# Gated cross-attention on one core: bulk loads and stores moved from ScalarE's DMA queue to SyncE's, and one gate product moved ahead of attention on TensorE

## The chip, the cores and the metric

The kernel runs on one core of a Trainium2 chip. The metric is the device time of one execution in microseconds (us). The five engines are TensorE (PE, with its weight loads as PEld), VectorE (DVE), ScalarE (ACT), GpSimd (POOL) and SyncE (SP). Each engine works through a list of its own in program order; engines and DMA transfers are tied together by semaphores. A DMA transfer is issued by an instruction in the list of SyncE or of ScalarE; these issues show in the trace as SPq and ACTq.

## What is computed

There are 32 batches; each has 112 rows of x (512 wide) and a memory of 375 keys (256 wide).

```python
memory_proj = memory @ W_mem.T                       # 375 x 512
attn = softmax(x @ memory_proj.T / sqrt(512))        # 112 x 375
memory_context = attn @ memory_proj                  # 112 x 512
gate = sigmoid(concat(x, memory_context) @ W_gate.T + b_gate)
fused = x + gate * memory_context
out = fused * rsqrt(mean(fused ** 2) + 1e-6) * norm_w
```

## The kernel before

All products are in float32r. Each operand is split into a high part (ScalarE writes it) and a low part (VectorE or GpSimd subtracts the high part from the raw data), and each product is three: high by high, high by low, low by high. The projection of the memory is folded: q = x W_mem (256 wide) goes against the raw memory for the scores, am = attn @ memory (256 wide) is what attention yields, and am goes through W_mem and through a folded gate weight afterwards.

The 32 batches form 4 groups of 8; a group has 896 rows, which are 7 tiles of 128. One pass of the loop `for s in range(OPENING, ENDING)` (s = 3 to 29), written once for each engine, is called step s here. The work of a step on TensorE (lines 532 to 549) is:

- score(s): the scores of batch s, 6 products.
- the q pieces that are due: where s mod 8 is 2 or 3, both halves of a unit of the group's rows stand here (`both` in the code); where it is 6 or 7, one half for the next group stands after attend.
- gate_x: x's share of the gate of a tile, 12 products, in the steps where `x_half_at(s)` names one. Before the change it stands ahead of attend(s-1) in a step without two q pieces, and behind it in a step with two.
- attend(s-1): am of the batch before, 9 products.
- gate_am(t) and context(t): am's share of the gate of tile t and its context, 6 products each, where `tile_at(s)` names a tile. They need am, turned, up to batch s-2.

Between score and attend the probabilities are turned: VectorE takes the maximum (L794), ScalarE the exponentials (exponentials, L606), VectorE transposes 32 x 32 blocks (turn_p, L800), SyncE moves the blocks with four DMAs of 48 KB (move_p, L273), ScalarE writes the high part (pT_high, L573) and VectorE the low part (pT_low, L781), one step later. In ScalarE's list pT_high(s-1) stands ahead of exponentials(s); in VectorE's list turn_p(s) stands ahead of pT_low(s-1). Between attend and gate_am the same happens to am: attended (L621), turn_am (L814), move_am with four DMAs of 32 KB (L280), amT_high (L573), amT_low (L781).

Loads and stores in the loop: the memory of a batch, both layouts in one transfer of 760 KB (load_mems, three buffers: batch n reuses the buffer of batch n - 3, so it waits for the low parts of that batch), a unit of the transposed x of the next group (load_xT, 672 KB or 448 KB, in the steps where s mod 8 is 2, 4 or 6), the rows of x of a tile (load_x, 256 KB, four buffers), and the store of a finished tile (256 KB, two buffers). Before the change they stand in ScalarE's list behind exponentials(s): load_mems(s + 2), load_xT, the store of the tile of step s-2, and behind the square of the tile of step s-1 load_x. SyncE's list holds only move_p(s) and move_am(s-1) in the loop:

```python
for s in range(OPENING, ENDING):          # SyncE, L335
    move_p(s)
    move_am(s - 1)
```

VectorE's order in a step (lines 923 to 945) is gate_context, maximum(s), fuse, turn_p(s), shares, pT_low(s-1), amT_low(s-2), norm, then the low parts of q and turn_am(s-1), then add_bias. GpSimd's (lines 1032 to 1039) is inverse_rms, the low parts of memT(s+1) and mem(s), and the low parts of a unit of xT where one is due.

Of the kernel before, what the change touches and what calls it, by code (L numbers as in the profile page):

```python
# [13 lines left out]
BATCHES, ROWS, D = 32, 112, 512  # L14
# [7 lines left out]
ALL_TILES = GROUPS * TILES  # L22
DC, EC = D // P, E // P
# [5 lines left out]
RAW = 3  # L29
UNITS = [(0, 336), (336, 336), (672, 224)]  # L30
N_UNITS = len(UNITS)
# [4 lines left out]
X_SLOTS = 4  # L36
# [4 lines left out]
LAST = ALL_TILES - 1  # L41
# [14 lines left out]
def tile_at(step):  # L56

    group, of = divmod(step - TILE_LAG, GROUP)
    return TILES * group + of if 0 <= group < GROUPS and of < TILES else None
# [7 lines left out]
def x_half_at(step):  # L67

    group, of = divmod(step - TILE_LAG, GROUP)
    return TILES * group + of + 2 if of > 0 else None  # L70
# [24 lines left out]
def x_load_at(step):  # L95

    group, of = divmod(step, GROUP)
    if of in (2, 4, 6) and group + 1 < GROUPS:
        return group + 1, of // 2 - 1
    return None  # L100


def build_gated_cross_attention(nc, x_d, xT_d, mems_d, first_d, wmT_d, wgT_d, b_d, nw_d, out_d):
    ctx = ExitStack()
    with ctx:
# [18 lines left out]
        xT_raw = sb("xT_raw", [P, DC * COLS])  # L124
# [124 lines left out]
        def _(sp):  # L249
            def load_xT(g, unit):  # L250
                c, n = UNITS[unit]
                if g > 1 or (g == 1 and unit > 0):
                    sp.wait_ge(xT_lo_ready, N_UNITS * (g - 1) + unit + 1)
                sp.dma_start(xT_raw[:, DC * c:DC * (c + n)],
                             xT_d[g, :, DC * c:DC * (c + n)]).then_inc(xT_loaded[unit], 16)
# [19 lines left out]
            def move_am(n):  # L275
                sp.wait_ge(blocks_am_ready, n + 1)
                if n >= 2:
                    sp.wait_ge(amT_lo_ready, n - 1)
                for q in range(Q):
                    sp.dma_start(amT_flat[n % 2][:, q], blocks_am_rows[n % 2][q]).then_inc(am_turned[n % 2], 16)  # L280

            def load_x(tile):
                sp.dma_start(x_rows[:, tile % X_SLOTS], x_d[tile]).then_inc(x_loaded[tile % X_SLOTS], 16)

            def store(tile):
                sp.wait_ge(y_ready, tile + 1)
                sp.dma_start(out_d[tile], y[:, tile % 2]).then_inc(y_stored[tile % 2], 16)

            def finish(tile):
                sp.wait_ge(h_ready, tile + 1)  # L290
                if tile + X_SLOTS < ALL_TILES:
# [37 lines left out]
            load_x(0)  # L329
            load_x(1)  # L330
            load_xT(1, 0)
            load_x(2)
            load_x(3)

            for s in range(OPENING, ENDING):  # L335
                move_p(s)
                move_am(s - 1)
            n = ENDING
            move_p(n)
            move_am(n - 1)  # L340
            move_p(n + 1)
            store(LAST - 5)
            finish(LAST - 4)
            move_am(n)
            move_am(n + 1)
# [12 lines left out]
        def _(pe):  # L358
# [67 lines left out]
            def gate_x(t, kinds=slice(0, 3)):  # L426
                if t == 1:
                    pe.wait_ge(wga_lo_ready, 1)
                if t >= 3:
                    pe.wait_ge(z_ready, t - 2)  # L430
                c = t % TILES * P
                for left, right in ((xT_hi, wgx_hi), (xT_hi, wgx_lo), (xT_lo, wgx_hi))[kinds]:
                    for i in range(DC):
                        mm = pe.matmul(gate_ps[t % 3][:], left[:, i, c:c + P], right[:, i],  # L434
                                       start=left is xT_hi and right is wgx_hi and i == 0, stop=False)
                if kinds.stop == 3:
                    mm.then_inc(gate_x_done, 1)
# [94 lines left out]
            for s in range(OPENING, ENDING):  # L532
                t = tile_at(s)
                both = len(q_pieces_at(s)) == EC
                score(s)
                if both:
                    for g, unit, half in q_pieces_at(s):
                        q_piece(g, unit, half)
                if x_half_at(s) is not None and not both:
                    gate_x(x_half_at(s))  # L540
                attend(s - 1)
                if x_half_at(s) is not None and both:
                    gate_x(x_half_at(s))
                if not both:
                    for g, unit, half in q_pieces_at(s):
                        q_piece(g, unit, half)
                if t is not None:
                    gate_am(t)
                    context(t)
# [21 lines left out]
        def _(act):  # L571
# [63 lines left out]
                act.wait_ge(z_ready, t + 1 + i)  # L635
                act.activation(z[:, t % 2, cols], z[:, t % 2, cols], ACT.Tanh, scale=0.5).then_inc(tanh_ready, 1)  # L636

            def load_x(tile):
                act.wait_ge(h_ready, tile - X_SLOTS + 1)
                act.dma_start(x_rows[:, tile % X_SLOTS], x_d[tile]).then_inc(x_loaded[tile % X_SLOTS], 16)  # L640

            def store(tile):
                act.wait_ge(y_ready, tile + 1)
                act.dma_start(out_d[tile], y[:, tile % 2]).then_inc(y_stored[tile % 2], 16)

            def load_mems(n):
                act.wait_ge(memT_lo_ready, n - RAW + 1)
                act.wait_ge(mem_lo_ready, n - RAW + 1)
                act.dma_start(raws[n % RAW], mems_d[n]).then_inc(mems_loaded[n % RAW], 16)

            def load_xT(g, unit):
                c, n = UNITS[unit]
                act.wait_ge(xT_lo_ready, N_UNITS * (g - 1) + unit + 1)
                act.dma_start(xT_raw[:, DC * c:DC * (c + n)],
                              xT_d[g, :, DC * c:DC * (c + n)]).then_inc(xT_loaded[unit], 16)

            half = DC // 2
            c, n = UNITS[0]
            act.wait_ge(first_loaded, 16)
# [58 lines left out]
            for s in range(OPENING, ENDING):  # L718
                t, before = tile_at(s), tile_at(s - 1)
                pT_high(s - 1)  # L720
                exponentials(s)
                if s + 2 < BATCHES:
                    load_mems(s + 2)
                if x_load_at(s) is not None:
                    load_xT(*x_load_at(s))
                if tile_at(s - 2) is not None:
                    store(tile_at(s - 2))
                if before is not None:
                    square(before)
                    if before + X_SLOTS < ALL_TILES:  # L730
                        load_x(before + X_SLOTS)
                amT_high(s - 2)
                split_memT(s + 1)
                if len(q_pieces_at(s)) == EC:
                    for g, unit, half in q_pieces_at(s):
                        q_high(g, unit, half)
                    split_mem(s)
                    attended(s - 1)
                else:
                    attended(s - 1)  # L740
                    split_mem(s)
                    for g, unit, half in q_pieces_at(s):
                        q_high(g, unit, half)
                if x_unit_at(s) is not None:
                    split_xT(*x_unit_at(s))
                if t is not None:
                    tanh(t)
# [358 lines left out]
```

## Time and profile before

| | |
|---|---|
| median of 3 runs | 302.57 us (302.42 to 304.87) |
| the profiled execution | 302.57 us, of which the span from first to last instruction is 300.8 us |
| granted TensorE clock, mean | 0.978 of 2.4 GHz |
| busy, share of the span | PE 93%, PEld 80%, POOL 63%, DVE 62%, ACT 58% |
| DMA queue of ScalarE (q10) | 37.63 MB, 39.6% of 16 DMA engines' span |
| DMA queue of SyncE (q1) | 23.47 MB, 27.1% |

Busy time counts instructions that compute; issuing a DMA is not counted. A high share of one engine does not yet say that it sets the time everywhere: a stretch has to be looked at by itself, for which a window gives the busy time of each engine in that stretch. In a timeline a row is a run of like instructions: its start, its length, the engine, the line, what it writes and reads, how many there were, and in brackets how long the engine was idle before it and what ended that.

### The profile page before, as it was taken

How to read it: one execution, taken by the hardware profiler on the slowest of the kernel's cores; microseconds unless marked ns; L12 is line 12 of the kernel's file. 1: busy time of each engine (PE TensorE's matmuls, PEld its weight loads, DVE VectorE, ACT ScalarE, POOL GpSimd, SP SyncE). 2: the span in 40 equal slices, each digit the busy share in tenths (PEclk: the TensorE clock that was granted, in tenths of full speed). 3: DMA queues.
4: the chain of work that ended last, by engine and by line, in shares of the span. 5: the costliest groups of instructions: out<-in, count | busy, mean ns of one | idle time of the engine just before them, and what ended most of it. 6: DMA issues, size and time to landing. Idle time of an engine off the chain costs nothing.

```text
span 300.8 us, 4880 instructions
## 1 busy us (share of the span) xinstructions
PE 279.7 (93%) x1479; PEld 241.1 (80%) x1479; DVE 187.6 (62%) x356; ACT 173.6 (58%) x363; POOL 188.6 (63%) x257
## 2 busy tenths in 40 slices
PE   7998939999999999999999999999999999989682
PEld 4977928889888998879888988879888998877561
DVE  4994735575566736675666646675666746666365
ACT  4764634655766745745766745755767755654232
POOL 1093704976686845976785945976785955675102
PEclk9999977999999999999999999999999999999798
DMA  7959585879757777778757677768757766642522
GB/s 276 422 180 325 141 280 152 253 215 277 209 145 205 225 206 241 209 219 260 213 171 229 186 200 226 222 208 266 213 171 222 198 174 195 171 120 44 143 79 78
DMA packets 52873, 61.41 MB, mean 204 GB/s; under 512 B 38640, under 2 KB 38896, under 8 KB 52592
## 3 DMA queue, kind: packets, MB, share of 16 engines
q10 hardware_dynamic: 11520, 37.63, 39.6%
q1 hardware_dynamic: 41328, 23.47, 27.1%
q8 instruction: 12, 0.20, 0.3%
q14 instruction: 13, 0.11, 0.1%
HBM read 43.25 MB, written 7.34 MB: 168 GB/s over the span
## 4 chain that ended last, share of the span: by engine, by line
PE 61%; DMA 11%; DVE 8%; SPq 7%; ACT 4%; POOL 4%; issue 2%; ACTq 1%; DVEq 0%; POOLq 0%
PE gate_ps L434 15%; DMA pT_raw<-blocks_p 9%; SPq L273 5%; PE ctx_ps L362 3%; PE gate_ps L362 3%; PE ctx_ps L364 3%; PE gate_ps L364 3%; PE gate_ps L369 3%; PE ctx_ps L369 3%; PE am_bank L369 3%; PE q_ps L369 3%; PE q_ps L362 3%; PE q_ps L364 3%; PE score_ps L362 3%; PE score_ps L369 3%; PE score_ps L364 3%
## 5 line engine op out<-in xcount | busy, mean ns | idle before, releaser
L992 POOL TENSOR_TENSOR memT_lo<-mems_raw,memT_hi 128x376 fp32r<-128x376 f32 x42 | 41.6, 1011 | 34.0 <-ACT memT_hi L573 34.0
L992 POOL TENSOR_TENSOR mem_lo<-mems_raw,mem_hi 128x256 fp32r<-128x256 f32 x66 | 48.4, 760 | 3.9 <-ACT mem_hi L573 3.9
L1017 POOL TENSOR_TENSOR guarded<-meansq,eps 128x1 f32<-128x1 f32 x27 | 7.1, 263 | 62.1 <-ACT work L631 62.1
L573 ACT ACTIVATE wgc_hi<-pT_raw 128x384 fp32r<-128x384 f32 x32 | 16.7, 523 | 41.9 <-DMA pT_raw<-blocks_p 41.9
L636 ACT ACTIVATE work<-work 128x512 f32<-128x512 f32 (+1 forms) x29 | 17.7, 615 | 24.9 <-DVE work L823 24.7
L830 DVE SCALAR_TENSOR_TENSOR ctx_ps<-work,ctx_ps 128x512 f32<-128x512 f32 x26 | 18.1, 696 | 19.8 <-ACT work L636 15.3
L992 POOL TENSOR_TENSOR xT_lo<-xT_raw,xT_hi 128x336 fp32r<-128x336 f32 (+1 forms) x36 | 29.8, 858 | 0.0
L434 PE MATMUL gate_ps<-wgx_hi,xT_lo 128*128 128x512 f32 x108 | 29.3, 394 | 0.0
L434 PE MATMUL gate_ps<-wgx_hi,xT_hi 128*128 128x512 f32 x108 | 29.3, 393 | 0.0
L434 PE MATMUL gate_ps<-wgx_lo,xT_hi 128*128 128x512 f32 x108 | 29.1, 391 | 0.0
L800 DVE STREAM_TRANSPOSE blocks_p<-probs 128x384 f32<-128x384 f32 x32 | 18.4, 576 | 12.9 <-ACT probs L606 11.0
L606 ACT ACTIVATE probs<-score_ps,shift 112x375 f32<-112x375 f32 x32 | 18.1, 566 | 13.8 <-DVE shift L794 13.8
L794 DVE TENSOR_REDUCE shift<-score_ps 112x1 f32<-112x375 f32 x32 | 17.5, 547 | 13.5 <-PE score_ps L369 13.2
L823 DVE TENSOR_TENSOR work<-gate_ps,b_gate 128x512 f32<-128x512 f32 (+1 forms) x29 | 19.3, 667 | 10.7 <-PE gate_ps L369 10.6
L847 DVE SCALAR_TENSOR_TENSOR work<-ctx_ps,rstd,norm_w 128x512 f32<-128x512 f32 x26 | 19.5, 750 | 8.6 <-POOL rstd L1019 8.3
L781 DVE TENSOR_TENSOR wgc_hi<-pT_raw,wgc_hi 128x384 fp32r<-128x384 f32 x32 | 20.2, 631 | 6.5 <-ACT wgc_hi L573 6.5
L434 PEld LDWEIGHTS gate_ps<-wgx_hi,xT_lo 128*128 128x128 f32 x108 | 20.6, 192 | 4.4
L434 PEld LDWEIGHTS gate_ps<-wgx_lo,xT_hi 128*128 128x128 f32 x108 | 20.3, 188 | 4.6
L992 POOL TENSOR_TENSOR memT_lo<-first_raw,memT_hi 128x376 fp32r<-128x376 f32 x20 | 20.7, 1052 | 5.0 <-ACT memT_hi L573 5.0
L992 POOL TENSOR_TENSOR mem_lo<-first_raw,mem_hi 128x256 fp32r<-128x256 f32 x30 | 23.1, 799 | 0.0
L781 DVE TENSOR_TENSOR amT_lo<-amT_raw,amT_hi 128x256 fp32r<-128x256 f32 x32 | 14.9, 465 | 13.1 <-ACT amT_hi L573 13.0
L362 PE MATMUL gate_ps<-wga_hi,amT_hi 128*128 128x512 f32 x56 | 18.3, 409 | 4.4 <-ACT amT_hi L573 4.4
(143 smaller groups left out, 703.8 us busy)
## 6 DMA issues: line engine op xcount, KB each, us to landing
mems_raw<-in_mems ACTq DMA_DIRECT2D x18, 760.0 KB, 4.8
first_raw<-in_mems ACTq DMA_DIRECT2D x9, 760.0 KB, 4.8
pT_raw<-blocks_p SPq DMA_DIRECT2D x128, 48.0 KB, 4.2
x_rows<-in_x ACTq DMA_DIRECT2D x23, 256.0 KB, 5.4
out<-work ACTq DMA_DIRECT2D x22, 256.0 KB, 5.2
amT_raw<-blocks_am SPq DMA_DIRECT2D x128, 32.0 KB, 2.5
xT_raw<-in_xT ACTq DMA_DIRECT2D x5, 672.0 KB, 6.0
mems_raw<-in_mems SPq DMA_DIRECT2D x2, 760.0 KB, 5.3
```

Of the source, the lines that this page charges most:

```text
L362: pe.matmul(out, l_hi, r_hi, start=first and i == 0, stop=False)
L364: pe.matmul(out, l_hi, r_lo, start=False, stop=False)
L369: mm = pe.matmul(out, l_lo, r_hi, start=False, stop=last and i == len(lefts) - 1)
L434: mm = pe.matmul(gate_ps[t % 3][:], left[:, i, c:c + P], right[:, i], start=left is xT_hi and right is wgx_hi and i == 0, stop=False)
L606: act.activation(probs[0:ROWS, 0:KEYS], scores[:, 0:KEYS], ACT.Exp, bias=shift[:, n % 2:n % 2 + 1], accum_out=total[:, n % 2:n % 2 + 1]).t ...
L636: act.activation(z[:, t % 2, cols], z[:, t % 2, cols], ACT.Tanh, scale=0.5).then_inc(tanh_ready, 1)
L781: return dve.tensor_tensor(out, in_, high.bitcast(F32), ALU.subtract)
L800: dve.transpose(turned_p[n % 2], probs_blocks).then_inc(blocks_p_ready, 1)
L823: dve.tensor_tensor(z[:, t % 2, cols], gate_ps[t % 3][:, cols], b_gate[:, cols], ALU.add).then_inc(z_ready, 1)
L830: dve.scalar_tensor_tensor(out=bank[:, cols], in0=z[:, t % 2, cols], scalar=1.0, in1=bank[:, cols], op0=ALU.add, op1=ALU.mult).then_inc(u_ ...
L847: dve.scalar_tensor_tensor(out=y[:, t % 2, cols], in0=bank[:, cols], scalar=rstd[:, t % 2:t % 2 + 1], in1=norm_w[:, cols], op0=ALU.mult, o ...
L992: return pool.tensor_tensor(out, in_, high.bitcast(F32), ALU.subtract)
```

## The change

On SyncE, each step now issues load_mems(s + 3), load_xT where one is due, and `finish` of the tile of step s-1 (load_x of the tile four later, then the store) behind move_am(s-1). load_mems(5) is issued in the opening, between load_xT(1, 0) and load_x(2). The issues and the helpers are gone from ScalarE, and so is the one store in SyncE's ending that the loop now covers. On TensorE, gate_x stands ahead of attend(s-1) in every step.

```diff
 # SyncE
             load_xT(1, 0)
+            load_mems(5)
             load_x(2)
             load_x(3)
 
             for s in range(OPENING, ENDING):
                 move_p(s)
                 move_am(s - 1)
+                if s + RAW < BATCHES:
+                    load_mems(s + RAW)
+                if x_load_at(s) is not None:
+                    load_xT(*x_load_at(s))
+                if tile_at(s - 1) is not None:
+                    finish(tile_at(s - 1))
             n = ENDING
             move_p(n)
             move_am(n - 1)
             move_p(n + 1)
-            store(LAST - 5)
             finish(LAST - 4)
 # TensorE
-                if x_half_at(s) is not None and not both:
+                if x_half_at(s) is not None:
                     gate_x(x_half_at(s))
                 attend(s - 1)
-                if x_half_at(s) is not None and both:
-                    gate_x(x_half_at(s))
 # ScalarE
                 pT_high(s - 1)
                 exponentials(s)
-                if s + 2 < BATCHES:
-                    load_mems(s + 2)
-                if x_load_at(s) is not None:
-                    load_xT(*x_load_at(s))
-                if tile_at(s - 2) is not None:
-                    store(tile_at(s - 2))
                 if before is not None:
                     square(before)
-                    if before + X_SLOTS < ALL_TILES:
-                        load_x(before + X_SLOTS)
                 amT_high(s - 2)
```

`finish` and SyncE's load_mems and load_xT are there already (lines 250 to 294).

## Rows read from the trace of the kernel before

**Rows 1.** The page, part 1: busy us, share of the span, instructions.

```profile
PE 279.7 (93%) x1479; PEld 241.1 (80%) x1479; DVE 187.6 (62%) x356; ACT 173.6 (58%) x363; POOL 188.6 (63%) x257
```

**Rows 2.** Windows: length, busy us (instructions) of PE to POOL, clock, DMA share, GB/s.

```profile
98.92:115.22 16.30, 16.27 (x103) 15.03 (x102) 9.40 (x20) 8.96 (x22) 11.22 (x17) 1.00 0.77 225
115.22:122.86 7.64, 7.64 (x41) 6.58 (x40) 5.15 (x10) 5.67 (x12) 4.40 (x7) 1.00 0.79 244
122.86:131.71 8.85, 8.13 (x41) 6.53 (x39) 5.66 (x10) 4.99 (x11) 8.77 (x12) 1.00 0.76 226
166.34:183.09 16.75, 16.27 (x103) 15.03 (x102) 9.30 (x20) 8.96 (x21) 12.65 (x18) 1.00 0.74 219
...
233.70:249.71 16.01, 16.01 (x103) 14.98 (x102) 9.82 (x20) 9.16 (x22) 12.88 (x19) 1.00 0.70 195
```

**Rows 3.** Timeline of the opening, 36 to 50 us: SyncE, ScalarE, TensorE.

```profile
36.92 2.49 SPq L280 DMA_DIRECT2D amT_raw<-blocks_am  x4
...
37.97 0.38 ACTq L649 DMA_DIRECT2D first_raw<-in_mems  x1
...
43.18 0.42 ACT L573 ACTIVATE amT_hi<-amT_raw 128x256 fp32r<-128x256 f32 x1 [4.61 <-DMA amT_raw<-blocks_am]
...
43.74 1.19 PE L362 MATMUL gate_ps<-wga_hi,amT_hi 128*128 128x512 f32 x2 [3.39 <-ACT amT_hi L573]
...
49.01 0.53 ACT L573 ACTIVATE wgc_hi<-pT_raw 128x384 fp32r<-128x384 f32 x1 [0.91 <-DMA pT_raw<-blocks_p]
```

**Rows 4.** Timeline of the ending, TensorE at score(31).

```profile
269.81 0.56 PE L362 MATMUL score_ps<-memT_hi,qT_hi 128*112 128x376 f32 x2 [0.90 <-POOL memT_lo L992]
```

**Rows 5.** Timeline: TensorE in steps 10, 11; am's chain in steps 26, 27, 29.

```profile
104.69 1.07 PE L434 MATMUL gate_ps<-wgx_hi,xT_hi 128*128 128x512 f32 x4
...
107.40 0.51 PE L362 MATMUL score_ps<-memT_hi,qT_hi 128*112 128x376 f32 x2
...
112.44 0.62 PE L362 MATMUL gate_ps<-wga_hi,amT_hi 128*128 128x512 f32 x2
...
241.15 2.49 SPq L280 DMA_DIRECT2D amT_raw<-blocks_am  x4
...
245.01 0.42 ACT L573 ACTIVATE amT_hi<-amT_raw 128x256 fp32r<-128x256 f32 x1 [0.34 <-DMA amT_raw<-blocks_am]
...
262.15 0.62 PE L362 MATMUL gate_ps<-wga_hi,amT_hi 128*128 128x512 f32 x2
...
262.40 0.47 ACT L621 ACTIVATE am<-am_bank,share 112x256 f32<-112x256 f32 x1 [0.63 <-issue]
...
263.38 2.48 SPq L280 DMA_DIRECT2D amT_raw<-blocks_am  x4
```

**Rows 6.** Timeline, steps 10 to 14: first load of a step, pT_high, TensorE's use.

```profile
100.81 0.33 ACTq L649 DMA_DIRECT2D mems_raw<-in_mems  x1
...
109.75 0.52 ACT L573 ACTIVATE wgc_hi<-pT_raw 128x384 fp32r<-128x384 f32 x1 [3.89 <-DMA pT_raw<-blocks_p]
...
125.39 0.53 ACT L573 ACTIVATE wgc_hi<-pT_raw 128x384 fp32r<-128x384 f32 x1 [2.13 <-DMA pT_raw<-blocks_p]
125.56 0.33 ACTq L649 DMA_DIRECT2D mems_raw<-in_mems  x1
...
127.63 0.39 PEld L369 LDWEIGHTS am_bank<-mem_hi,wgc_hi 128*112 128x112 f32 x3 [0.34 <-DVE wgc_hi L781]
...
128.07 0.64 PE L362 MATMUL gate_ps<-wga_hi,amT_hi 128*128 128x512 f32 x2
...
132.67 0.52 ACT L573 ACTIVATE wgc_hi<-pT_raw 128x384 fp32r<-128x384 f32 x1 [0.99 <-DMA pT_raw<-blocks_p]
```

**Rows 7.** Timeline of SyncE's queue in steps 10 and 11.

```profile
102.05 2.61 SPq L273 DMA_DIRECT2D pT_raw<-blocks_p  x4
106.36 2.49 SPq L280 DMA_DIRECT2D amT_raw<-blocks_am  x4
111.46 2.56 SPq L273 DMA_DIRECT2D pT_raw<-blocks_p  x4
```

More of the change, by code:

```diff
@@ L283, in load_x @@
                 sp.dma_start(x_rows[:, tile % X_SLOTS], x_d[tile]).then_inc(x_loaded[tile % X_SLOTS], 16)
-            def store(tile):
-                sp.wait_ge(y_ready, tile + 1)
-                sp.dma_start(out_d[tile], y[:, tile % 2]).then_inc(y_stored[tile % 2], 16)
             def finish(tile):
@@ L636, in tanh @@
                 act.activation(z[:, t % 2, cols], z[:, t % 2, cols], ACT.Tanh, scale=0.5).then_inc(tanh_ready, 1)
[L638 to L655, printed above, removed]
             half = DC // 2
```

## The prediction

> **What bounds the kernel now.** I read the page's busy line first, then a table of the loop's steps by windows, then the timelines of single engines in the few steps that are longer than their work. A step s is one pass of the loop over batches (s = 3 to 29); step 10 starts when PE starts score(10), at 98.92 us. The busy line [rows 1] says that PE works 93% of the span. The windows [rows 2] say more: step 12 lasts 7.64 us with PE busy 7.64, and steps 26 and 27 together 16.01 with PE busy 16.01. These steps are pure PE time; whatever is late in them is late behind a product that runs. So an edit off PE can gain only what PE idles. That is little: steps 10 and 11 last 16.30, which is 0.29 over steps 26 and 27 (the same products); steps 18 and 19 last 16.75, 0.74 over; step 13 lasts 8.85 against 7.64, 1.2 over. Beside the loop there is one wait of 3.39 us in the opening [rows 3] and one of 0.90 us in the ending [rows 4]. All else PE fills. It follows that the change can gain two or three microseconds, and that it can lose more, if it makes PE wait in steps that are now full.
>
> **Part one: gate_x ahead of attend.** Only steps with two q pieces change their order on PE, and of these only those that also hold a gate_x: steps 10, 18 and 26. No product is added or dropped. What moves is attend(s-1), later by the length of gate_x, 104.69 to 107.40 = 2.71 us [rows 5]. Who waits for attend(9)? The row am(9) goes ScalarE (attended), VectorE (turn_am), SyncE (move_am, four DMAs), ScalarE (amT_high), and then PE's gate_am in step 11. I price that chain from rows. In step 29, PE leaves attend at 262.15, attended starts at 262.40 and the first DMA issues at 263.38: 1.23 us. The four issues take 2.48. Landing: with little else on the DMA engines, issues ended at 243.64 and amT_high started at 245.01, 1.37 later [rows 5]. From the start of amT_high to the start of gate_am is 43.18 to 43.74 = 0.56 [rows 3]. With attend(9) ending at 107.40, gate_am can start at 107.40 + 1.23 + 2.48 + 1.37 + 0.56 = 113.04. PE now reaches it at 112.44, of which 0.29 is the idle time above, so it would be there at 112.15. A wait of 0.89 us appears. Less what these step pairs already lose, that is +0.60 in steps 10 and 11, +0.15 in 18 and 19, and +0.89 in 26 and 27: **+1.6 us**. Ends: with a landing as slow as in the opening (39.41 to 43.18, 3.77 us) the wait is 2.40 longer in each, so +8.8; if the chain is just fast enough, the old idle times go as well, -1.0. I take the 1.37: in the new order nothing stands ahead of move_am(9) on the queue but move_p(10).
>
> **Part two: loads and stores from ScalarE's queue to SyncE's.** ScalarE loses three or four issues a step, 0.33 us and more each [rows 6]. Its idle time is what hides them now, so their going gains nothing directly. SyncE gets them: three or four at 0.33 (ScalarE's price) to 0.65 us (a quarter of the 2.61 that four moves take, [rows 7]), 1.0 to 2.6 us a step. Between move_am(9), which ends at 108.85, and move_p(11) at 111.46 SyncE has 2.61 us free; I cost the issues themselves at nothing, as long as that gap is there. Of the waits that come with them, h_ready and y_ready are over by then, since fuse and norm stand ahead of turn_am in VectorE's list, and move_am has waited for turn_am. Only the low half of mem(s) on GpSimd can still be open; behind that wait stands move_p(s+1), and behind that ScalarE's pT_high and exponentials. Rival (b) prices it.
>
> What costs is the place of the transfers. So far move_p(s+1) and the loads start at about the same time on two queues. Now all the loads stand on one queue ahead of move_p(s+1). How long does a move behind such a heap take? With mems, xT, out and x issued from 100.81 on, and the move from 102.05 on, pT_high started at 109.75: 8.94 us after the first load [rows 6, 7]. Without xT it was 125.56 to 132.67, 7.11. In most steps this is harmless, since the loads would be issued about as early as now or earlier, and pT has slack behind gate_x. In step 11 it isn't: SyncE ends move_am(9) only at 107.40 + 1.23 + 2.48 = 111.11, and then comes the heap with xT, whose load the new order puts at the end of step 10. pT(11) lands at 111.11 + 8.94 = 120.05. From pT_high to the start of gate_am the shortest chain that PE waited on is 125.39 to 128.07 = 2.68, in step 13 [rows 6]: exponentials, turn_p and pT_low stand in between, in that order on VectorE. So gate_am(8) starts at 122.73. PE, which starts step 12 at 113.04 + 2.78 (112.44 to 115.22, [rows 2, 5]) = 115.82, would reach it 4.86 us into the step (7.64 less the 2.78 of gate_am and context) at 120.68. Wait: 2.05 us, in step 12 and, alike, in step 20. In step 28 there is no xT: 111.11 + 7.11 + 2.68 = 120.90, a wait of 0.22. Steps 13 and 21 get back 0.3 each: PE's attend in step 13 waited 0.34 for pT_low [rows 6], behind a move that had the xT load of step 12 beside it. Part two: 4.3 - 0.6 = **+3.7 us**. Ends: nothing, if a move lands 1.37 us after its issue whatever stands ahead; 1.3 more in each of the three groups of steps, if SyncE's four issues take 0.65 instead of 0.33 us. I take 8.94, the row nearest to it in kind and bytes.
>
> The Trainium skill, DMA: Bandwidth & Descriptors, section Issuing engines are not separate DMA queues, says that DMAs from several engines run on the same 16 DMA engines and interleave, so that issuing from more than one saves only issue time. By that rule the heap would cost step 12 nothing but SyncE's issues; it is the first rival below.
>
> **Gains.** In the opening, amT(1) is held up: move_am(1) was issued from 36.92 to 39.41, the load of mems(5) started beside it at 37.97, and amT_high waited until 43.18; PE idled 3.39 us [rows 3]. The change issues mems(5) behind load_xT(1, 0) (its wait for the low half of mem(2) then stands ahead of load_x(2), load_x(3) and move_p(3)), so amT(1) could land at 39.41 + 1.37, some 2.4 us earlier. What is late next: pT(3), which landed at 49.01 behind the same bytes and still stands behind them, now all on one queue. I keep 0.5 us (ends 0 and 2.4). In the ending, mems(31) is issued a little earlier, so pT(29) and with it ScalarE's memT_high(31) come sooner; of the 0.90 us wait before score(31) [rows 4] I count 0.5 (ends 0 and 0.9). Together **-1.0 us**.
>
> **Sum.** 1.6 + 3.7 - 1.0 = +4.3. The profiled execution took 302.57 us (span 300.8, and 1.8 around it), which is also the median of the three runs: 302.57 + 4.3 = **306.9 us**. About 1%, some 3 us, is what a measurement of this kernel can tell from no change.
>
> **Rivals.** (a) The heap delays nobody: the loads are through before the move needs the DMA engines. For it: the moves land 1.37 us after their issue when alone. Against it: with the heap of step 10 under way the move took 5.09 us from its last issue (104.66 to 109.75). Then part two costs nothing and 1.6 - 0.6 - 1.0 = 0 is left: 302.6. (b) Slower still: SyncE becomes the bound. Its list in a step is 2.61 + 2.49 of moves and four issues; at 0.65 each that is 7.70 us, over the 7.64 of a clean step, and it also stands still until the low half of mem(s) is done. From four issues at 0.64 on it decides. With that 0.06 and 0.5 us of standing in each of the eight steps with an xT load, 4.5 us come on top: 311.4. Against it: 0.33 us an issue on ScalarE. (c) Faster: attend(9) is late but amT still lands in time, and what goes is the collisions. The idle times of steps 11 and 19 go (-1.0), with the opening's 2.4, the ending's 0.9 and the 0.6 of steps 13 and 21: 302.57 - 4.9 = 297.7. Against it: the 113.04 above, whose terms are all measured, and pT(3).
>
> **How the numbers follow.** Forecast 0.50, with its own range 305.0 to 309.0; (a) 0.30; (b) 0.12; (c) 0.08. The range 301.8 to 310.0 holds the forecast, (a) and the near part of (b). Over 1% slower is above 305.6: nine tenths of the forecast and all of (b), 0.57. Within 1%: (a) and the rest of the forecast, 0.35. Faster by over 1%: (c), 0.08.
>
> **What would show it.** Right: in steps 11, 19 and 27 PE waits about 0.9 us before gate_am for amT_high; in steps 12 and 20 it waits about 2 us inside attend for pT_low, with ScalarE before it waiting for the DMA of pT, and in step 28 hardly; steps 4 to 9 stay at their lengths; the issues on ScalarE are gone and SyncE's gap behind move_am is filled. Wrong: steps 10 and 11 keep 16.3 us or less (part one fails); step 12 stays at 7.6 although step 11 grew (part two fails, rival a); many steps grow a little, and SyncE is never idle (rival b); the wait of 3.39 us in the opening goes and step 3 ends 2 us earlier (rival c).

## The result, and the profile after

The changed kernel took 316.81 us (median of 3 runs, 314.52 to 317.41) beside 302.57 us before: a ratio of 1.0428, 95% interval 1.0318 to 1.054. It is slower by 14 us; the forecast was 306.9 us, the range ended at 310.0. The profiled execution after took 317.96 us with a span of 316.1 us, 15.3 us over the span before. It is a slow one, at a granted clock of 0.958 beside 0.968 to 0.975 in the three timed runs, so its steps add up to more than the 14 us. Every ratio is to executions of the kernel before that were taken beside the run (beside the experiments their medians were 303.4 to 306.7 us), and not the quotient of two medians shown here. Step lengths and waits come from one profiled execution each, and steps at the edge of a wait differ by 2 us or so from one execution to the next.

The page's part 1 of the kernel after, for [rows 1]; ScalarE and VectorE run as many instructions as before, PE is 6.2 us busier with the same 1479 products, and its share has fallen:

```profile
PE 285.9 (90%) x1479; PEld 245.2 (78%) x1479; DVE 184.1 (58%) x356; ACT 171.9 (54%) x363; POOL 191.3 (61%) x257
```

More busy time for the same products means a slower clock. The windows of the kernel after show where: steps 3, 4, 5, then 10 and 11, 12, 13, 20 and 28. The columns are as in [rows 2]; the granted clock is the third number from the end.

```profile
34.17:44.46 10.29, 8.04 (x52) 6.93 (x51) 6.83 (x14) 4.52 (x11) 5.44 (x6) 1.00 0.62 169
44.46:59.39 14.93, 9.86 (x40) 7.97 (x40) 5.39 (x11) 6.14 (x12) 6.50 (x10) 0.77 0.65 211
59.39:67.09 7.70, 7.70 (x40) 6.60 (x39) 5.88 (x10) 4.57 (x11) 7.62 (x10) 1.00 0.82 255
101.29:118.33 17.04, 16.30 (x104) 14.93 (x102) 8.94 (x20) 9.10 (x21) 10.73 (x16) 1.00 0.58 164
118.33:132.30 13.97, 10.85 (x40) 8.60 (x40) 5.40 (x11) 6.77 (x13) 8.16 (x12) 0.76 0.60 174
132.30:139.96 7.66, 7.66 (x40) 6.64 (x39) 5.15 (x10) 3.93 (x9) 6.54 (x9) 0.99 0.85 288
191.19:204.82 13.63, 10.94 (x41) 8.77 (x41) 5.39 (x11) 6.66 (x13) 7.58 (x11) 0.75 0.61 176
263.64:272.05 8.41, 7.99 (x40) 6.70 (x40) 5.32 (x11) 4.92 (x11) 5.54 (x8) 1.00 0.69 201
```

Steps 10 and 11 lost 0.74 us against [rows 2], step 12 lost 6.33 (7.64 to 13.97), step 13 won back 1.19. Steps 18 to 21 show the same pattern (+5.2 together), steps 26 to 28 a mild one (+1.8). In the opening step 3 won 4.7 us (14.97 to 10.29) and step 4 lost 7.3 (7.62 to 14.93). The timeline of the kernel after says what ended each wait:

```profile
42.88 3.29 SPq L273 DMA_DIRECT2D pT_raw<-blocks_p  x4
...
52.93 0.52 ACT L573 ACTIVATE wgc_hi<-pT_raw 128x384 fp32r<-128x384 f32 x1 [7.46 <-DMA pT_raw<-blocks_p]
...
53.50 0.98 PE L364 MATMUL am_bank<-mem_hi,wgc_hi 128*112 128x256 f32 x3 [5.02 <-ACT wgc_hi L573]
...
111.04 2.48 SPq L280 DMA_DIRECT2D amT_raw<-blocks_am  x4
113.62 0.54 SPq L266 DMA_DIRECT2D mems_raw<-in_mems  x1
114.21 0.43 SPq L254 DMA_DIRECT2D xT_raw<-in_xT  x1
...
115.16 0.65 SPq L290 DMA_DIRECT2D out<-work  x1
115.91 2.82 SPq L273 DMA_DIRECT2D pT_raw<-blocks_p  x4
...
114.89 0.42 ACT L573 ACTIVATE amT_hi<-amT_raw 128x256 fp32r<-128x256 f32 x1 [2.61 <-DMA amT_raw<-blocks_am]
...
115.45 0.70 PE L364 MATMUL gate_ps<-wga_hi,amT_hi 128*128 128x512 f32 x2 [0.74 <-ACT amT_hi L573]
115.99 0.63 PE L366 MATMUL gate_ps<-wga_lo,amT_hi 128*128 128x512 f32 x2
...
124.16 0.52 ACT L573 ACTIVATE wgc_hi<-pT_raw 128x384 fp32r<-128x384 f32 x1 [4.82 <-DMA pT_raw<-blocks_p]
...
124.74 0.61 PE L364 MATMUL am_bank<-mem_hi,wgc_hi 128*112 128x256 f32 x3 [2.40 <-ACT wgc_hi L573]
...
126.41 0.98 PE L371 MATMUL am_bank<-mem_hi,wgc_hi 128*112 128x256 f32 x3 [0.72 <-DVE wgc_hi L754]
127.18 1.05 PE L364 MATMUL gate_ps<-wga_hi,amT_hi 128*128 128x512 f32 x2
```

The reader is to see three things. PE waits 0.74 us before gate_am in step 11 (0.72 in step 19, 0.71 in step 27). In step 12 it waits 2.40 us for the high part of pT(11), which landed 10.54 us after the first load ahead of it was issued (113.62 to 124.16), and 0.72 us for the low part. And behind that a pair of products of the same size takes 1.05 us instead of 0.63 (127.18 beside 115.99): the granted clock has gone from its upper level, 2.4 GHz, to its lower one, 1.2 GHz. In part two alone (below), where it stayed up, attend's last products to the end of step 12 took 3.24 us (123.81 to 127.05); here they took 5.89 (126.41 to 132.30), 2.65 more.

### The profile page after: what moved, and what is told of

It is laid out like the page before. It is cut to its first block and busy times, and to the rows that moved or that the text cites. A ratio compares the mean times of both kernels' runs of the same rounds, so it can differ in the third digit from the quotient of the medians.

```text
span 316.1 us, 4880 instructions
## 1 busy us (share of the span) xinstructions
PE 285.9 (90%) x1479; PEld 245.2 (78%) x1479; DVE 184.1 (58%) x356; ACT 171.9 (54%) x363; POOL 191.3 (61%) x257
## 5 line engine op out<-in xcount | busy, mean ns | idle before, releaser
L990 POOL TENSOR_TENSOR guarded<-meansq,eps 128x1 f32<-128x1 f32 x27 | 12.0, 444 | 70.8 <-ACT work L631 70.8
L364 PE MATMUL am_bank<-mem_hi,wgc_hi 128*112 128x256 f32 x96 | 17.8, 296 | 14.4 <-ACT wgc_hi L573 14.4
L621 ACT ACTIVATE am<-am_bank,share 112x256 f32<-112x256 f32 x32 | 15.2, 474 | 28.7 <-issue 26.1
L364 PEld LDWEIGHTS am_bank<-mem_hi,wgc_hi 128*112 128x112 f32 x96 | 14.8, 183 | 18.8 <-ACT wgc_hi L573 16.9
L436 PE MATMUL gate_ps<-wgx_hi,xT_hi 128*128 128x512 f32 x108 | 29.3, 393 | 0.0
L965 POOL TENSOR_TENSOR xT_lo<-xT_raw,xT_hi 128x336 fp32r<-128x336 f32 (+1 forms) x36 | 28.9, 836 | 0.2
L787 DVE STREAM_TRANSPOSE blocks_am<-am 128x256 f32<-128x256 f32 x32 | 14.2, 444 | 20.5 <-ACT am L621 20.2
```

Of the source, the lines that this page charges most:

```text
L364: pe.matmul(out, l_hi, r_hi, start=first and i == 0, stop=False)
L621: act.activation(am[0:ROWS], am_ps, ACT.Copy, scale=share[:, n % 4:n % 4 + 1]).then_inc(am_ready, 1)
L787: dve.transpose(turned_am[n % 2], am_blocks).then_inc(blocks_am_ready, 1)
L965: return pool.tensor_tensor(out, in_, high.bitcast(F32), ALU.subtract)
```

## The experiments

My first theory was that the loads in SyncE's queue are the loss, and that the late attend only decides which loads stand ahead of which move. The rival was that the late attend alone does it. The first two runs take the two parts of the change one by one.

**Part one alone.** The kernel before with

```diff
-                if x_half_at(s) is not None and not both:
+                if x_half_at(s) is not None:
                     gate_x(x_half_at(s))
                 attend(s - 1)
-                if x_half_at(s) is not None and both:
-                    gate_x(x_half_at(s))
```

> The kernel before with part one of the change alone: gate_x ahead of attend in steps 10, 18 and 26; all loads stay on ScalarE's queue. Theory (the loss is the loads in SyncE's queue ahead of the block moves): the three waits of about 0.7 us before gate_am in steps 11, 19 and 27 stay, the opening and step 4 are as before, and step 12 gets no wait above 1 us, because a move is not held by loads on the other queue; about 304.2 us, 303.5 to 306. Rival (the late attend alone sets everything late, the queue is harmless): steps 12 and 20 keep their 6 us, about 314 us.

318.38 us, ratio 1.0487 (1.0411 to 1.0564): all of the loss, and the theory fell. But the rival was wrong as well: steps 12 and 20 are clean (7.61, 7.71 us), and the loss stands in steps 11, 19 and 27 (13.20, 15.02, 13.29 us). The timeline of this run:

```profile
108.08 2.48 SPq L280 DMA_DIRECT2D amT_raw<-blocks_am  x4
...
110.01 0.34 ACTq L647 DMA_DIRECT2D mems_raw<-in_mems  x1
...
115.07 0.42 ACT L571 ACTIVATE amT_hi<-amT_raw 128x256 fp32r<-128x256 f32 x1 [4.43 <-DMA amT_raw<-blocks_am]
...
115.63 0.70 PE L362 MATMUL gate_ps<-wga_hi,amT_hi 128*128 128x512 f32 x2 [3.22 <-ACT amT_hi L571]
```

am(9) was moved 1.7 us later than in [rows 7] (108.08 beside 106.36; 2.3 us later, counted from the start of step 10), met the next load on ScalarE's queue (110.01), and landed 6.99 us after its first issue. In steps 19 and 27 it took 7.97 and 7.08, with the load 1.44 and 0.65 us behind the first issue. In the changed kernel, where that load was issued behind the move on the same queue (2.58 us after the first issue), it took 3.85 (111.04 to 114.89), and 3.84 and 3.83 in steps 19 and 27. Behind the wait of 3.22 us the granted clock fell here as well: it was 0.61 from gate_am to the end of step 11.

**Part two alone.** The changed kernel with those lines turned back.

> The changed kernel with attend ahead of gate_x again in steps 10, 18 and 26: part two alone. Theory (one queue; the late attend only decides which loads stand ahead of the moves of steps 11 and 19): the opening keeps its loss of 2.6 us (step 3 shorter by 4.7, step 4 longer by 7.3), steps 12 and 20 lose most of their 6 us since the moves of step 11 are issued ahead of the 672 KB load again; about 306 us, 304.5 to 309. Rival (order alone): 302.6 us, nothing left. Second rival (the loads hold the moves wherever attend stands): steps 12 and 20 keep their 6 us and the time stays near 315 us.

307.36 us, ratio 1.0057 (0.9986 to 1.0127), which does not exclude no change. The first theory held in place and nearly in size: step 3 10.30, step 4 14.57, steps 12 and 20 9.86 and 9.94 us. In step 12 the two waits are smaller, and the clock stays up behind them, as the last line shows (timeline of this run):

```profile
122.14 0.61 PE L364 MATMUL am_bank<-mem_hi,wgc_hi 128*112 128x256 f32 x3 [1.02 <-ACT wgc_hi L575]
...
123.81 0.61 PE L371 MATMUL am_bank<-mem_hi,wgc_hi 128*112 128x256 f32 x3 [0.70 <-DVE wgc_hi L756]
124.25 0.63 PE L364 MATMUL gate_ps<-wga_hi,amT_hi 128*128 128x512 f32 x2
```

So the parts don't add: 4.9% and 0.6% alone, 4.3% together. Part two shields am(9) from the loads of step 11 and puts those of step 10 ahead of pT(11) instead.

**The clock's share.** The changed kernel with products of no use, into attend's bank, ahead of the wait; attend's first product overwrites them.

```diff
-            def attend(n):
+            def attend(n, dummies=0):
+                if dummies:
+                    pe.wait_ge(am_ready, n)
+                for i in range(dummies):
+                    pe.matmul(am_bank[:, 0:E], wm_hi[:, i % DC, 0:P], wm_hi[:, i % DC], start=True, stop=True)
...
-                attend(s - 1)
+                attend(s - 1, {4: 38, 12: 18, 20: 18}.get(s, 0))
```

> The changed kernel with extra products of no use, written into attend's bank and overwritten by attend, before the wait for pT in step 4 (38 of them, about 4.5 us at full clock) and in steps 12 and 20 (18 each, about 2.1 us). They fill the wait and don't shorten it. Theory (besides the wait itself, the lower granted clock after it costs some 2.3 us in step 4 and 3 us in each of steps 12 and 20): the granted clock stays near 1.00 through these steps, step 4 is 12.6 us instead of 14.9, steps 12 and 20 about 10.8 instead of 13.9 and 13.6; total about 308.5 us (307 to 311). Rival (the longer products have another cause, such as DMA writing to the same memory): the steps keep their length, total 316 to 317 us.

311.87 us, ratio 1.0281 (1.0186 to 1.0376). Windows of steps 4, 12 and 20 of this run:

```profile
44.91:57.55 12.64, 12.51 (x79) 11.22 (x79) 5.31 (x11) 5.87 (x12) 5.53 (x8) 1.00 0.73 225
117.44:127.44 10.00, 10.00 (x59) 8.82 (x58) 5.31 (x11) 5.85 (x12) 5.50 (x8) 1.00 0.75 225
187.33:197.51 10.18, 10.09 (x58) 8.84 (x58) 5.30 (x11) 5.84 (x12) 5.50 (x8) 1.00 0.75 218
```

The clock is 1.00 in all three, and they are shorter by 2.29, 3.97 and 3.45 us though PE does more. Steps 5, 13 and 21 give back 1.0 each (step 13 is 8.66 instead of 7.66), and steps 22 and 30 rise by 1.4 and 1.3 us, which is why the total stayed 3 us above what I expected. Net of the step behind each that is 1.3, 3.0 and 2.4 us. Not all of it is the clock's. This row of the same run shows that pT(11) landed 4.53 us after the start of step 12, beside 5.83 in the changed kernel (118.33 to 124.16):

```profile
121.97 0.52 ACT L577 ACTIVATE wgc_hi<-pT_raw 128x384 fp32r<-128x384 f32 x1 [3.52 <-DMA pT_raw<-blocks_p]
```

pT(3) and pT(19) landed 1.3 and 1.4 us sooner in the same way, though no transfer was edited, and why is open. That alone is as much as the whole net of step 4. What the run shows is that the clock stays up when the wait is filled; from attend's last products to the end of step 12 it then takes 3.22 us (124.22 to 127.44), 2.67 less than in the changed kernel, which agrees with the 2.65 above.

**The bytes ahead of pT(11).** The changed kernel with the 672 KB load of xT one step later.

```diff
-                if x_load_at(s) is not None:
+                if x_load_at(s) is not None and s % GROUP != 2:
                     load_xT(*x_load_at(s))
+                if s % GROUP == 3 and x_load_at(s - 1) is not None and s > OPENING:
+                    load_xT(*x_load_at(s - 1))
```

> The changed kernel with the 672 KB load of xT issued one step later (steps 11 and 19 in place of 10 and 18), all else the same, the late attend too. Theory (the moves of pT(11) and pT(19) wait for what stands ahead of them on the same queue): 1272 KB instead of 1944 KB stand ahead, so they land some 3 us earlier; step 28 of the changed kernel, which has no xT ahead, is the pattern: waits of 0.42 us, 8.41 us long, full clock. Steps 12 and 20 fall from 13.97 and 13.63 to about 8.4 us, total about 11 us less than the changed kernel, near 306 us (304 to 309). Rival (the late start of the moves alone, or SyncE's issue time of 0.43 us): steps 12 and 20 stay above 12 us.

310.08 us, ratio 1.0174 (1.0095 to 1.0253); the span is 8.4 us below that of the changed kernel, of about 11 expected. Step 12 fell to 8.30, step 20 to 8.72 us; steps 13 and 21 rose to 9.83 and 9.32, since ScalarE now waits for xT. The timeline of this run:

```profile
111.78 0.54 SPq L266 DMA_DIRECT2D mems_raw<-in_mems  x1
...
113.37 2.62 SPq L273 DMA_DIRECT2D pT_raw<-blocks_p  x4
...
119.29 0.53 ACT L575 ACTIVATE wgc_hi<-pT_raw 128x384 fp32r<-128x384 f32 x1 [1.80 <-DMA pT_raw<-blocks_p]
...
121.54 0.61 PE L373 MATMUL am_bank<-mem_hi,wgc_hi 128*112 128x256 f32 x3 [0.34 <-DVE wgc_hi L756]
```

pT(11) landed 7.51 us after the first load (111.78 to 119.29) instead of 10.54: 3.03 us for 672 KB less on its own queue. The first load was issued 12.33 us after the start of step 10 in both. Of the 3.03 us, 0.70 is one issue less ahead of the move (1.59 beside 2.29 us from the first load to the move), and 2.33 is its landing (5.92 beside 8.25 us from its own first issue), which the bytes ahead of it set.

**The load beside am(9).** Part one alone, with ScalarE's loads moved behind amT_high, first in all steps, then in steps 11, 19 and 27 only.

```diff
+                amT_high(s - 2)
                 if s + 2 < BATCHES:
                     load_mems(s + 2)
...
-                amT_high(s - 2)
```

> Part one alone (gate_x ahead of attend in steps 10, 18 and 26, loads on ScalarE's queue) with ScalarE issuing the loads of a step after amT_high of that step instead of ahead of it, in all steps. The first theory fell with part one alone, which took 318.38 us with steps 11, 19 and 27 of 13.2, 15.0 and 13.3 us. New theory: the late attend starts the move of am(9) at 108.1 instead of 106.4, and the 760 KB of mems(13) that ScalarE's queue starts at 110.0 share the DMA engines with it, so that it lands after 7.0 us. With the loads issued behind amT_high nothing can start ahead of its landing: it lands within 5 us, the waits before gate_am fall from 3.2 us to 1 us or less, the clock stays up, steps 11, 19 and 27 come to 8.5 us; total 304 us (302.5 to 307). Rival (what slows it is the 1.9 MB of step 10 that are still under way, or the late start alone): steps 11, 19 and 27 stay above 12 us, total 315 us or more.

317.21 us, ratio 1.0403 (1.032 to 1.0486). Steps 11, 19 and 27 came down to 9.18, 9.33 and 9.17 us, not quite to the 8.5 expected; the total hardly moved, where 304 had been expected. The later loads made memT late (waits of 0.4 to 1.2 us before score in steps 11, 13, 21, 28 and 29, and 2.13 before score(31)), and step 4 took 14.8 us as in the changed kernel.

> Part one alone (318.38 us), with ScalarE issuing amT_high of steps 11, 19 and 27 ahead of the loads of these three steps; all other loads as before. In the run with all loads behind amT_high the wait before gate_am went from 3.22 us to none and steps 11, 19 and 27 to 9.2 to 9.3 us, but the later loads cost as much elsewhere (memT late in seven steps, the opening). Theory (the load that ScalarE's queue starts in step 11 shares the DMA engines with the moves of am(9), and that alone makes part one dear): steps 11, 19 and 27 come from 13.2, 15.0 and 13.3 us to 8.5 to 9.3, no more than 0.8 us is lost in each of the steps behind them, total 304 to 308 us. Rival (the late start of am(9) or the loads of step 10 are enough): these steps stay above 12 us, total 315 us or more.

315.54 us, ratio 1.0367 (1.0292 to 1.0442). The timeline of this second run:

```profile
108.31 2.48 SPq L280 DMA_DIRECT2D amT_raw<-blocks_am  x4
...
112.28 0.42 ACT L571 ACTIVATE amT_hi<-amT_raw 128x256 fp32r<-128x256 f32 x1 [1.97 <-DMA amT_raw<-blocks_am]
112.34 0.37 ACTq L647 DMA_DIRECT2D mems_raw<-in_mems  x1
...
116.18 3.06 SPq L280 DMA_DIRECT2D amT_raw<-blocks_am  x4
...
118.74 0.33 ACTq L647 DMA_DIRECT2D first_raw<-in_mems  x1
...
123.78 1.12 PE L362 MATMUL gate_ps<-wga_hi,amT_hi 128*128 128x512 f32 x2 [2.36 <-ACT amT_hi L571]
```

With the load behind its landing am(9) lands after 3.97 us, not 6.99 (3.85 in steps 19 and 27): the collision is shown. But the next move, am(10) at 116.18, now meets the loads of step 12 and lands after 7.04, and steps 12 and 20 take 11.84 and 12.12 us. My total of 304 to 308 was wrong: the loss moved one step on.

**The opening.** The changed kernel with the moves of p(3) ahead of four loads.

```diff
             load_x(1)
+            move_p(OPENING)
             load_xT(1, 0)
             load_mems(5)
```

> The changed kernel with the block moves of p(3) issued after x(0) and x(1) and ahead of xT(1,0), mems(5), x(2) and x(3) in the opening; the rest as in the changed kernel. blocks_p(3) is written by 39.4 us, so the moves can go at 40.8 instead of 42.88. Theory (they waited for the loads ahead of them): pT(3) lands by 45 us instead of 52.93, the 5.0 us wait in step 4 goes, and its half-clock products with it; step 4 back from 14.9 to about 7.6 us, total about 309.5 us (308 to 311). Rival (the slow part is the chip's bandwidth, about 2.4 MB under way, whatever the order): pT(3) still lands after 50 us, total above 314 us.

315.19 us, ratio 1.0355 (1.0236 to 1.0475). The timeline of this run:

```profile
44.53 0.51 ACT L575 ACTIVATE wgc_hi<-pT_raw 128x384 fp32r<-128x384 f32 x1
...
52.67 0.42 ACT L575 ACTIVATE amT_hi<-amT_raw 128x256 fp32r<-128x256 f32 x1 [4.41 <-DMA amT_raw<-blocks_am]
...
53.23 0.70 PE L366 MATMUL gate_ps<-wga_hi,amT_hi 128*128 128x512 f32 x2 [3.06 <-ACT amT_hi L575]
```

pT(3) was there by 44.5 us instead of 52.9, so it had waited for the loads; but the next move behind them, am(2), took its place, and steps 3 to 5 went from 32.9 to 31.8 us only. Next I put both moves ahead, in the kernel before and in part two alone:

```diff
+            load_mems(5)
+            move_p(OPENING)
             sp.wait_ge(wgx_lo_ready, DC)
             load_x(0)
+            move_am(OPENING - 1)
             load_x(1)
             load_xT(1, 0)
```

> The kernel before with another order in the opening alone: SyncE issues mems(5), the moves of p(3), x(0), the moves of am(2), and only then x(1), xT(1,0), x(2) and x(3); ScalarE no longer loads mems(5). Theory (small moves wait for the loads around them): amT(1) lands 2 us earlier as in the changed kernel, pT(3) by 46 us and amT(2) by 48.5 us; step 3 falls from 15.0 to about 10.3 us with the clock at its upper level, steps 4 and 5 stay at 7.6 to 8.5; about 4.5 us less than the kernel before (298 us beside 302.6). Rival (the opening is bound by the bytes of its loads, and moving one only moves the wait, as in the run with p(3) alone moved ahead): steps 3 to 5 together stay within 1 us of the 30.8 us that they take before, no difference.

306.2 us, ratio 1.0102 (1.0047 to 1.0157). Steps 3 to 5 took 11.82, 7.61 and 11.14 us, 30.6 in sum beside 30.8 before: the rival was right, the wait went on to pT(4). Steps 12 and 20, where nothing was edited, took 9.94 and 10.07 us: am(10), with a load on the other queue 2.81 us behind its first issue, landed after 7.44 us. That the load is the cause is not shown: in the kernel before the same load stood 2.83 us behind, and am(10) landed after 4.94.

> All loads on SyncE's queue, attend ahead of gate_x again (part two alone) and the opening's order as in the run beside it. Part two alone showed a span 5 us above the kernel before: 2.3 us in the opening, 2.2 us in each of steps 12 and 20, less about 1.5 us elsewhere. Theory: the opening's loss goes and the opening gains 4.5 us as in the run beside it; steps 12 and 20 keep their 1.7 us of waits; about 300.5 us on the scale of 302.6 for the kernel before (299 to 302), above the run beside it by 1 to 3 us. Rival (one queue costs nothing by itself): equal to the run beside it within 0.5 us.

303.35 us, ratio 0.9991 (0.9938 to 1.0043); steps 3 to 5 took 29.3 us, steps 12 and 20 9.33 and 9.75. That is 302.3 on the scale of 302.57, 1.8 over what I expected, and the order of the two runs is the other way round: with this opening one queue is the better one. The theory's gain of 4.5 us in the opening came to 1.5.

**Fewer bytes ahead of single moves.** The last kernel, with xT's 672 KB as two halves in two steps and x(2), x(3) behind the moves of p(4).

```diff
             load_xT(1, 0)
-            load_x(2)
-            load_x(3)
...
+                    if s == OPENING + 1:
+                        load_x(2)
                     move_am(s - 1)
+                if s == OPENING + 1:
+                    load_x(3)
...
+                if s % GROUP == 1 and 1 <= s // GROUP < GROUPS - 1:
+                    load_xT_half(s // GROUP + 1, 0)
+                if s % GROUP == 2 and x_load_at(s) is not None:
+                    load_xT_half(s // GROUP + 1, 1)
```

> The run with one queue, the old order of attend and the new order in the opening (span 301.5 us), with fewer bytes ahead of single moves: xT of the first unit for groups 2 and 3 loaded as two halves of 336 KB in steps 9 and 10 (17 and 18), and x(2) and x(3) issued behind the moves of p(4). Theory (a move waits for the bytes ahead of it on its queue): pT(11) and pT(19) land 1.5 us earlier and the waits of 0.5 to 0.9 and 0.7 us in steps 12 and 20 go, these steps 7.6 to 8.0 us instead of 9.3 and 9.8; pT(4) lands 2 us earlier and step 5 is 8.2 us instead of 9.8; span about 296.5 us, 298 us in all, 1.5% faster than the kernel before. Rival (the waits only move one step on, as xT a whole step later did in steps 13 and 21): the sum of steps 12 and 13 stays above 17.5 us, no gain over the run before it.

298.96 us, ratio 0.9813 (0.9758 to 0.9867): 1.9% faster than the kernel before. Step 20 is 7.61 us, as expected; step 12 is 8.68 and step 5 8.87, both above what was expected, and step 6 took 1.0 us back (9.52 to 10.48). The span is 4.1 us shorter than in the last run, of which 2.4 stand in the loop. Another 1.7 stand in the ending, where nothing was edited: from the last attend on the same 25 products kept PE busy for 5.03 us at a clock of 1.00, in place of 6.58 at 0.76. Windows of steps 3 and 20 of this run:

```profile
34.73:46.55 11.82, 9.57 (x52) 8.22 (x51) 7.17 (x14) 5.61 (x13) 6.98 (x8) 0.86 0.67 191
...
181.70:189.31 7.61, 7.61 (x41) 6.58 (x39) 5.15 (x10) 5.56 (x12) 4.24 (x7) 1.00 0.67 184
```

Two edits of this kernel follow. Part one of the change put back into it (the lines of the first experiment):

> The fastest kernel so far (one queue, opening's new order, xT in halves; 298.96 us) with part one of the change put back: gate_x ahead of attend in steps 10, 18 and 26. Theory: the three waits of 0.7 us before gate_am with 0.3 us more each come back (3 us), and 1608 KB stand ahead of pT(11) and pT(19), between the 1272 KB of the run with xT later (waits of 0.34 to 0.7 us) and the 1944 KB of the changed kernel (2.4 and 0.7 us): about 1.6 us of waits in each of steps 12 and 20 in place of 0.7 and 0, the clock mostly up; about 303 us (301 to 306). Rival (the late attend sets a wait over 2 us whatever stands ahead, and the clock falls each time): 310 us or more. Second rival (harmless once the bytes are spread): within 1 us of 299.

308.11 us, ratio 1.0187 (1.0133 to 1.024). In steps 18 to 22 and 27 the windows give a clock of 1.00, so the first rival is out; the second is too. I had 303 and was 5 us short. The span is 9.3 us over that of the run without part one. Steps 11, 19 and 27 account for 3.0 of it, with the waits before gate_am as expected (0.71, 0.74, 0.72 us); steps 12 and 20 for 3.4 (step 20 took 10.43 us, with waits of 1.50 and 0.70), where 2.5 was expected. Not expected were 1.2 in step 28, 0.7 in steps 6 and 22, and 0.9 from score(31) on, where the clock was at 0.76 again. pT(11) landed 8.42 us after the first load (110.44 to 118.86) behind 1608 KB, between the 7.51 and the 10.54 of the runs above (pT(19): 7.93, 9.70 and 10.77 with 1272, 1608 and 1944 KB).

And products of no use in step 3, ahead of its two waits:

```diff
                 high_lefts(am_ps, turned, memory)
+                if n == OPENING - 1:
+                    fill(10)
                 pe.wait_ge(pT_lo_ready, n + 1)
```

(and `fill(8)` ahead of gate_am(0)'s wait for amT; `fill` writes the bank of context).

> The fastest kernel so far with extra products of no use in step 3: 10 ahead of the wait for pT_lo(2) (1.27 us) and 8 ahead of the wait for amT(1) (0.98 us), written into the bank of context and overwritten by it. Theory (two short waits, 1.6 us apart, are enough for the clock to fall to its lower level, and the products behind them pay for it): the granted clock of step 3 goes from 0.86 to 1.00 and step 3 from 11.82 to about 10.4 us; about 297.6 us in all. Rival (the clock falls for what the engine did earlier): step 3 stays at 11.8 us.

300.09 us, ratio 0.9916 (0.9869 to 0.9962). Step 3 took 10.28 us at a clock of 1.00, as expected; steps 5 and 6 gave most of it back (8.87 to 9.61 and 10.48 to 10.99 us), waiting for pT. Step 12 fell by 1.07 us and the ending rose by 2.0, with the clock at 0.76 behind the wait before the last attend, though neither was edited. There is no gain in all.

## Why the prediction was wrong

The direction held, and so did the places of the two big terms; one size and two signs did not. By the prediction's own steps:

- **Part one, +1.6.** Three waits of 0.89 us were forecast, 0.74, 0.72 and 0.71 came; steps 10 and 11, 18 and 19, 26 and 27 lost 2.0 us in sum. The chain of 1.23, 2.48, 1.37 and 0.56 us came out as priced (attend ended at 109.81, gate_am started at 115.45). The reason given was too narrow, though. The prediction said that nothing stands ahead of move_am(9) on its queue. Part one alone shows that a load on the other queue slows it just as well: 6.99 us to land, and a wait of 3.22, near the upper end of +8.8 that was kept for the range. It is part two that took this load away.
- **Part two, +3.7.** Over steps 12, 13, 20, 21 and 28 the loss was 10.9 us. This is the step that failed, by size: 7.2 us are missing in it. First, the landing: 8.94 us was taken, from a move that stood on another queue than the loads; behind them on one queue it was 10.54. The first load was issued at 113.62, where the forecast's 111.11 plus the 2.37 us by which step 10 started later gives 113.48. So the waits were 3.12 us in step 12 (2.40 ahead of attend for the high part, 0.72 inside it for the low part, where the forecast had all of it) and 2.64 in step 20, instead of 2.05. Second, and larger, the clock was at its lower level behind them. The prediction had no term for that, though the opening's rows held it: in [rows 3] gate_am behind its 3.39 us of waiting took 1.19 us for two products instead of 0.62 [rows 5]. From attend's last products to the end of the step it took 2.65 us in step 12 and 2.07 in step 20 (5.30 us, beside 3.23 in part two alone), 4.7 us in sum; steps 13 and 21 gave back 2.2 us in place of the 0.6 forecast.
- **The opening, -0.5.** Steps 3 to 5 lost 2.1 us. amT(1) came 2.2 us earlier (41.02 beside 43.18), the 3.39 us wait shrank to 0.98 and the clock stayed up: step 3 won 4.7. But pT(3) landed at 52.93 instead of 49.01, and step 4 lost 7.3. The prediction named pT(3) as next and did not add up the bytes ahead of it: mems(5) had come to stand on its own queue.
- **The ending, -0.5.** It lost about 0.6 us: PE's wait before score(31) is 1.10 us, 0.90 before [rows 4]. This sign was missed as well, and no run was made on it. The prediction's sentence that PE fills all else passes over a wait of 2.73 us before the last attend of the kernel before (281.31, clock 0.78 behind it); after the change it was 2.39.
- **Rival (a)**, the harmless heap, is refuted by the landing times above. **Rival (b)**, SyncE as the bound, too: its issues took 0.43 to 0.65 us, yet steps 14 to 16 keep 9.51, 9.47 and 7.61 us. **Rival (c)**'s sign, the wait of the opening gone, was there for step 3 and given back in step 4.

The Trainium skill, DMA: Bandwidth & Descriptors, section Issuing engines are not separate DMA queues, has it that issuing from several engines saves only issue time. Here the measurement differs and decides: which queue a load is on changed when the same small move landed (3.83 to 3.85 us with the load behind it on its own queue, 6.99 to 7.97 with it on the other, where it also started 0.65 to 1.93 us nearer to the move's first issue; no run put it at the same moment on either queue). The section Queues, rings and completion order of the same page says that each DMA engine keeps a ring for each queue row and takes turns between the rows. That agrees with both runs: a move waits for what is ahead in its own ring (3.03 us for 672 KB, one issue included), and shares with what is in another.

Three things stay open: why a load at the same distance behind am(10) on the other queue left it 4.94 us in the kernel before and 7.44 in another run, which moves steps 12 and 20 by 2 us; why pT landed 1.3 us sooner in the run with products of no use; and what decides whether the clock falls behind the last wait of the ending.

## What to carry to other kernels

For every small transfer on the path, add up the bytes that stand ahead of it on its own queue and those that run beside it on the others, at the moment of its issue; moving a load, or delaying the move by 1.7 us, changes both sums. Split or postpone the large load, not the small move, and check which move stands behind the new place. And price a new wait of TensorE with the products behind it at the lower clock as well, as one end of the range: in step 12 it nearly doubled the cost.

## What the runs showed of the hardware

- A wait can cost as much again after it ends: with 2.40 and 0.72 us of idle time in step 12 the products behind ran at the lower clock and cost 2.65 us more; with 1.02 and 0.70 us (part two alone) they ran at the upper one. Products of no use in the wait kept it up, at 1.00. The length of the wait alone did not decide: 1.50 and 0.70 us in step 20 of the run with part one put back left it up; before the last attend 2.44 us left it up in the fastest run (PE busy 5.03 us for 25 products), and 1.89 us in the run before that did not (6.58 us).
- A 128 KB move (four DMAs of 32 KB) that took 3.83 to 3.97 us from first issue to use took 6.99, 7.97 and 7.08 with a 760 KB load and a store started on the other queue from 1.93, 1.44 and 0.65 us behind its first issue. With a load 2.8 us behind it took 4.94 in one run and 7.44 in another.
- Behind loads on its own queue pT(11) landed 7.51, 8.42 and 10.54 us after the first of them with 1272, 1608 and 1944 KB ahead. Over pT(11) and pT(19) of all the runs with these loads on SyncE's queue it was 7.5 to 7.9, 8.3 to 9.7 and 9.2 to 10.8 us: a trend, not a price per byte.
